# One transpose per block for the shares, two for z, four chunks of rows, and a new order of the steps

### What does this kernel compute?

```python
# x: (8, 16, 16, 64)
f, g, v = xf @ Wf + bf, xf @ Wg + bg, xf @ Wh + bh
beta = softmax(einsum('bnd,bmd->bnm', g, f))
t = gamma * (einsum('bnm,bmd->bnd', beta, v) @ Wo + bo) + x
y = layernorm(t)
t = t + softmax(y @ y^T / 8) @ y
z = layernorm(t)
probs = softmax(z @ gate_w + gate_b)                 # 16 experts
top_probs, top_idx = top_k(probs, 2)                 # shares scaled to sum 1
dispatch = sum(one_hot(top_idx, 16) * top_probs)     # (tokens, 16)
hidden = silu(z @ w1[e]) * (z @ w2[e])               # every expert, hidden 128
out = t + sum over e of dispatch[:, e] * (hidden @ w3[e])
```

### Which lines change?

The four tiles of shares are transposed at once as one 128 x 64 tile, so that `dT` has tile and expert on its 64 partitions. The z transposes take both images at a time, so that the second image's z lies in the lower partitions of the bank and is moved by a copy of its own. The load of the rows has four chunks of two pairs with a semaphore each, in place of chunks of two and six pairs. PLAN is a new order of the same steps, and HELD gives other delays for pairs.

```diff
@@ -122,7 +122,7 @@
         share = sb("share", [P, ALL, 2])
         hot = sb("hot", [P, 2, ALL, E])
         disp = sb("disp", [P, ALL, E])
-        dT = sb("dT", [E, 2, N])
+        dT = sb("dT", [T * E, 2, P])
         dd = sb("dd", [P, 2, PAIRS, N])
         w12 = dd[:, 1].rearrange("p a n -> p (a n)").rearrange("p (e h) -> p e h", e=E)
 
@@ -223,8 +223,7 @@
         acc_ok = sem("acc_ok")
 
         rows_out = sem("rows_out")
-        dd_first_in = [sem(f"dd_first_in{i}") for i in range(2)]
-        dd_rest_in = [sem(f"dd_rest_in{i}") for i in range(2)]
+        dd_in = [[sem(f"dd_in{i}_{q}") for q in range(PAIRS // 2)] for i in range(2)]
         stored = [sem(f"stored{i}") for i in range(2)]
 
         block = ctx.enter_context(nc.Block())
@@ -282,20 +281,20 @@
 
 
         PLAN = """
-            xT0 b_hi0 w_T0 w_in0 w_hi0 xs_lo0 xT1 xT2 w_lo0 b_lo0 xT3 xs_lo1 xs_lo2 f0 xs_lo3 f_lo0 w12_hi0 f1
-            f2 f_lo1 g0 g1 f_lo2 g_lo0 v0 g2 g_lo1 g_lo2 f3 f_lo3 v1 g3 w12_hi1 g_lo3 w12_hi2 v_add0 v_add1
-            w12_lo0 v2 wo0 v3 w12_lo1 v_add2 s0 w12_lo2 s1 v_add3 max0 w12_hi3 max1 s2 maxT0 s3 max2 max3 maxT1
-            max_lo0 maxT2 max_lo1 maxT3 sT0 sT1 oT0 oT1 o00 w12_lo3 max_lo2 max_lo3 o0_den0 o0_mult0 o0_add0 o01
-            o0_den1 o0_mult1 sT2 o0_add1 bn10 var10 bn11 eps10 var11 eps11 yc0 yc1 y0 sT3 oT2 oT3 o02 o0_den2
-            o0_mult2 o03 yT0 y1 o0_den3 o0_mult3 o0_add2 o0_add3 bn12 yT1 bn13 var12 eps12 yc2 var13 sc0 eps13
-            y2 yc3 sc1 ctx0 yT2 y3 ctx1 yT3 ctx_den0 sc2 sc3 ctx_mult0 ctx_add0 bn20 var20 eps20 zc0 ctx_den1 z0
-            zT0 ctx2 ctx_mult1 ctx_add1 z_lo0 lg0 bn21 var21 lg_add0 top0 index0 gap0 E eps21 route0 E ctx3 E
-            zc1 z1 rows0 E E ctx_den2 ctx_den3 ctx_mult2 ctx_add2 E bn22 zT1 ctx_mult3 ctx_add3 E z_lo1 E var22
-            E E lg1 lg_add1 E top1 eps22 zc2 index1 E E gap1 E E z2 bn23 E route1 var23 E E rows1 E E zT2 z_lo2
-            E E lg2 lg_add2 eps23 E E top2 E index2 E E gap2 route2 E zc3 z3 E rows2 E zT3 E E z_lo3 E lg3 E
-            lg_add3 E E top3 E E index3 E E E E E gap3 E route3 E E E E E rows3 E E E E E E E E E E E E E E E
+            xT0 xT1 w_T0 w_in0 b_hi0 xs_lo0 w_hi0 w_lo0 b_lo0 xT2 xs_lo1 f0 xs_lo2 f_lo0 f1 f_lo1 g0 g_lo0 g1
+            xT3 xs_lo3 g_lo1 f2 v0 f_lo2 g2 f3 v1 f_lo3 g_lo2 w12_hi0 v_add0 w12_lo0 w12_hi1 v_add1 g3 v2 v_add2
+            g_lo3 v3 s0 w12_hi2 s1 v_add3 w12_hi3 s2 max0 w12_lo1 max1 s3 maxT0 max2 max_lo0 w12_lo2 maxT1 max3
+            max_lo1 maxT2 max_lo2 sT0 maxT3 sT1 wo0 oT0 max_lo3 oT1 o00 w12_lo3 o0_den0 o0_mult0 o0_add0 o01 sT2
+            bn10 o0_den1 o0_mult1 var10 sT3 eps10 o0_add1 bn11 var11 yc0 y0 oT2 eps11 yc1 oT3 o02 o0_den2 yT0 y1
+            o03 o0_mult2 o0_den3 o0_add2 o0_mult3 bn12 var12 o0_add3 yT1 sc0 eps12 sc1 yc2 ctx0 bn13 var13 ctx1
+            eps13 ctx_den0 y2 ctx_mult0 yT2 yc3 ctx_add0 y3 yT3 bn20 sc2 var20 eps20 ctx_den1 zc0 z0 ctx_mult1
+            ctx2 zT0 sc3 ctx_add1 z_lo0 lg0 bn21 lg_add0 top0 var21 index0 gap0 E E eps21 route0 E ctx3 zc1
+            rows0 z1 E E ctx_den2 ctx_mult2 ctx_den3 E zT1 ctx_mult3 ctx_add2 ctx_add3 E bn22 var22 z_lo1 E bn23
+            E E E lg1 lg_add1 top1 E index1 eps22 E E zc2 E gap1 z2 E route1 E E rows1 E zT2 var23 z_lo2 E E
+            eps23 lg2 E E E lg_add2 top2 zc3 E index2 E gap2 E route2 z3 E rows2 E E zT3 E E z_lo3 E lg3 E
+            lg_add3 top3 E E E E E index3 E E E gap3 E route3 E E E E E rows3 E E E E E E E E E E E E E E E E
             """
-        HELD = {0: 1, 1: 1, 2: 2, 3: 2, 4: 2, 5: 1, 7: 2}
+        HELD = {0: 2, 1: 1, 3: 1, 4: 2, 5: 2}
 
         def steps():
             for word in PLAN.split():
@@ -373,7 +372,7 @@
             for b in range(BLOCKS):
 
                 sp.wait_ge(dT_ok, b + 1)
-                sp.dma_start(d_dram[b], dT[:, b % 2, :]).then_inc(rows_out, 16)
+                sp.dma_start(d_dram[b].rearrange("e (t n) -> t e n", t=T), dT[:, b % 2, :]).then_inc(rows_out, 16)
                 sp.wait_ge(rows_out, 16 * (b + 1))
                 if b == 1:
 
@@ -382,10 +381,11 @@
 
                     sp.wait_ge(xo_ok, pth(b - 2, PAIRS - 1))
                 rows = d_dram[b].rearrange("(p two) n -> two p n", two=2)
-                for pairs, loaded in ((slice(0, 2), dd_first_in), (slice(2, PAIRS), dd_rest_in)):
+                for q in range(PAIRS // 2):
+                    pairs = slice(2 * q, 2 * q + 2)
                     for half in range(2):
                         sp.dma_start(dd[HALF * half:HALF * half + HALF, b % 2, pairs, :],
-                                     rows[half, pairs].partition_broadcast(HALF)).then_inc(loaded[b % 2], 16)
+                                     rows[half, pairs].partition_broadcast(HALF)).then_inc(dd_in[b % 2][q], 16)
                 if b >= 2:
                     store(b - 2)
             store(BLOCKS - 2)
@@ -502,14 +502,16 @@
                                              bias=score_bias[:, 0:1], scale=SCORE_SCALE).then_inc(e1_ok[i], 1)
                 if step == "zT":
                     act.wait_ge(zT_ready, b + 1)
-                    split(zs[:, b], zT_bank[b], z_hi_ok)
+                    for i in range(IPB):
+                        last = nc.scalar.activation(zs[0:HALF, b, img(i)], zT_bank[b][rows64(i), 0:TOK], ACT.Copy)
+                    last.then_inc(z_hi_ok, 1)
                 if step == "rows":
 
                     act.wait_ge(dT_ready, b + 1)
                     if b >= 2:
 
                         act.wait_ge(rows_out, 16 * (b - 1))
-                    nc.scalar.activation(dT[:, b % 2, :], dT_bank[0:E, :], ACT.Copy).then_inc(dT_ok, 1)
+                    nc.scalar.activation(dT[:, b % 2, :], dT_bank[0:T * E, 0:P], ACT.Copy).then_inc(dT_ok, 1)
 
             def expert(b, e):
                 act.wait_ge(h1_ready, nth(b, e))
@@ -680,7 +682,10 @@
                                             ALU.mult).then_inc(done, 1)
                 if step == "z_lo":
                     dve.wait_ge(z_hi_ok, b + 1)
-                    lo_part(zs[HALF:P, b], zT_bank[b], zs[:, b]).then_inc(zs_ok, 1)
+                    for i in range(IPB):
+                        last = nc.vector.tensor_tensor(zs[HALF:P, b, img(i)], zT_bank[b][rows64(i), 0:TOK],
+                                                       zs[0:HALF, b, img(i)].bitcast(F32), ALU.subtract)
+                    last.then_inc(zs_ok, 1)
                 if step == "lg_add":
                     lb = lg_bank[b]
                     dve.wait_ge(lg_ready, b + 1)
@@ -741,16 +746,14 @@
             def weigh(b, p):
 
                 dve.wait_ge(o_ready, pth(b, p))
+                if p % 2 == 0:
+                    dve.wait_ge(dd_in[b % 2][p // 2], 32 * (b // 2 + 1))
                 if p == 0:
-                    dve.wait_ge(dd_first_in[b % 2], 32 * (b // 2 + 1))
                     if b >= 2:
 
                         dve.wait_ge(fold_ready, b - 1)
                     dst = acc[:, b % 2]
                 else:
-                    if p == 2:
-                        dve.wait_ge(dd_rest_in[b % 2], 32 * (b // 2 + 1))
-
                     if p >= 3:
                         dve.wait_ge(acc_ok, ath(b, p - 2))
                     elif b >= 1:
@@ -878,8 +881,8 @@
                     if b >= 1:
 
                         pe.wait_ge(dT_ok, b)
-                    for t in range(T):
-                        last = nc.tensor.transpose(zT_bank[b][0:HALF, col(t)], tile_ln(b, t), ident[:])
+                    for j in range(JT):
+                        last = nc.tensor.transpose(zT_bank[b][:, col(j)], ln[:, b, j, 1:1 + IPB * C], ident[:])
                     last.then_inc(zT_ready, 1)
                 if step == "lg":
                     pe.wait_ge(zs_ok, b + 1)
@@ -906,9 +909,8 @@
                         pe.wait_ge(e1_ok[1], BLOCKS)
                     else:
                         pe.wait_ge(zs_ok, b + 1)
-                    for t in range(T):
-                        last = nc.tensor.transpose(dT_bank[0:E, col(t)], disp[:, b * T + t, :], ident[:])
-                    last.then_inc(dT_ready, 1)
+                    nc.tensor.transpose(dT_bank[0:T * E, 0:P], disp[:, tiles(b), :].rearrange("p t e -> p (t e)"),
+                                        ident[:]).then_inc(dT_ready, 1)
 
             def pair_out(b, p):
 
```

### What does the profiler show before the change?

One profiled execution on the slowest core, in us unless ns is written; L12 is line 12 of the kernel. 1 busy time (PEld: TensorE's weight loads), 2 busy tenths in 40 slices (PEclk: granted clock), 3 DMA queues, 4 the chain that ended last, 5 costly groups with the idle time before them and its releaser, 6 DMA issues.

```text
span 163.5 us, 2445 instructions
## 1 busy us (share of the span) xinstructions
PE 149.9 (92%) x772; PEld 99.9 (61%) x772; DVE 121.4 (74%) x368; ACT 69.7 (43%) x120; POOL 57.2 (35%) x55
## 2 busy tenths in 40 slices
PE   2799598999989999995999997999999999999992
PEld 1557486787869875570756745466474375484452
DVE  6563999198877998966969789786689865765661
ACT  3527735552657462441544225344342263343300
POOL 3004593013520400444193343533244363333630
PEclk9999758999999999999999999999999999999998
DMA  2246650000000008960049900896000006991001
GB/s 67 67 122 200 196 127 4 0 0 0 4 0 0 0 10 184 209 124 2 0 118 204 197 8 8 213 205 127 4 0 2 0 8 163 194 196 30 0 0 32
DMA packets 13952, 12.37 MB, mean 76 GB/s; under 512 B 3636, under 2 KB 9780, under 8 KB 13940
## 3 DMA queue, kind: packets, MB, share of 16 engines
q1 hardware_dynamic: 13780, 12.22, 33.3%
q10 hardware_dynamic: 160, 0.00, 0.1%
HBM read 11.56 MB, written 0.66 MB: 75 GB/s over the span
## 4 chain that ended last, share of the span: by engine, by line
PE 55%; DVE 16%; DMA 11%; SPq 6%; issue 4%; POOL 3%; ACT 2%; DVEq 0%; POOLq 0%
PE bank L774 53%; DMA dd<-dispatch_rows 8%; DVE neg_max L626 3%; DMA dd<-in_L_ffn_w_dram 2%; DVE xo L759 2%; DVE ln L679 2%; DMA dispatch_rows<-dT 1%; DVE ks L605 1%; POOL rstd L424 1%; DVE qs L586 1%; SPq L336 1%; SPq L363 1%; SPq L387 1%; PE bank L882 1%; DVE stats L659 1%
## 5 line engine op out<-in xcount | busy, mean ns | idle before, releaser
L519 ACT ACTIVATE sil<-bank 128x512 f32<-128x512 f32 x64 | 38.2, 596 | 57.4 <-PE bank L774 54.1
L738 DVE TENSOR_TENSOR probs<-sil,bank 128x512 f32<-128x512 f32 x64 | 43.3, 683 | 16.3 <-ACT sil L519 15.7
L774 PE MATMUL bank<-zs,w_hi 128*128 128x512 f32 x128 | 53.8, 420 | 0.4 <-DVE probs L738 0.4
L439 POOL TENSOR_TENSOR acc<-acc,xo 128x512 f32<-128x512 f32 x26 | 33.7, 1295 | 56.9 <-DVE xo L759 56.3
L774 PE MATMUL bank<-zs,w_lo 128*128 128x512 f32 x128 | 50.5, 394 | 0.0
L774 PEld LDWEIGHTS bank<-zs,w_hi 128*128 128x128 f32 x128 | 24.1, 188 | 18.2 <-issue 11.4
L774 PE MATMUL bank<-probs,w_sb 128*64 128x512 f32 x128 | 31.6, 606 | 1.8 <-DVE xo L759 1.7
L774 PEld LDWEIGHTS bank<-zs,w_lo 128*128 128x128 f32 x128 | 24.2, 189 | 3.9
L759 DVE TENSOR_TENSOR xo<-bank,dd 128x512 f32<-128x512 f32 x28 | 19.1, 686 | 3.7 <-DMA dd<-dispatch_rows 2.2
L774 PEld LDWEIGHTS bank<-probs,w_sb 128*64 128x64 f32 x128 | 7.8, 135 | 17.4 <-issue 12.3
L419 POOL TENSOR_TENSOR w_lo<-dd,w_hi 128x1024 fp32r<-128x1024 f32 x4 | 9.5, 2405 | 13.8 <-ACT w_hi L481 13.8
(11 more groups left out here) (111 smaller groups left out, 181.2 us busy)
## 6 DMA issues: line engine op xcount, KB each, us to landing
dd<-dispatch_rows SPq DMA_DIRECT2D x8, 768.0 KB, 10.4
dd<-in_L_ffn_w_dram SPq DMA_DIRECT2D x16, 128.0 KB, 3.0
dd<-dispatch_rows SPq DMA_DIRECT2D x8, 256.0 KB, 4.0
x_sb<-in_x_dram SPq DMA_DIRECT2D x4, 128.0 KB, 2.3
w_sb<-in_L_ffn_w_dram SPq DMA_DIRECT2D x1, 512.0 KB, 4.1
out_dram<-t SPq DMA_DIRECT2D x8, 64.0 KB, 6.4
dispatch_rows<-dT SPq DMA_DIRECT2D x4, 32.0 KB, 1.6
wo_aug<-in_L_conv_Wo_dram SPq DMA_DIRECT2D x2, 2.0 KB
```

The source lines that it names most:

```text
L439: nc.gpsimd.tensor_tensor(acc[:, b % 2], acc[:, b % 2], xo[:, p % 2, :], ALU.add).then_inc(acc_ok, 1)
L519: nc.scalar.activation(sil[:, e % 2, :], h1_bank[e % 2][:], ACT.Silu).then_inc(sil_ok, 1)
L738: nc.vector.tensor_tensor(hid[:, e % HIDS, :], sil[:, e % 2, :], h2_bank[e % 2][:], ALU.mult).then_inc(hid_ok, 1)
L774: return nc.tensor.matmul(out_, lhsT, rhs, start=start, stop=stop)
```

### How fast was the old version?

| | before |
|---|---|
| median of 3 runs | 164.62 us |
| profiled execution: time, span | 165.4 us, 163.5 us |
| TensorE matmul busy | 149.9 us (92%), 772 instructions |
| VectorE busy | 121.4 us (74%), 368 instructions |
| ScalarE busy | 69.7 us (43%), 120 instructions |
| GpSimd busy | 57.2 us (35%), 55 instructions |
| granted TensorE clock, mean | 0.975 |
| chain that ended last, by engine | PE 55%, DVE 16%, DMA 11%, SP queue 6% |

### Faster or slower?

New time over old: 0.971, so faster.

The changed kernel takes 159.47 us (median of 4 runs, 159.27 to 159.78), the kernel before 164.88 us (4 runs, 163.45 to 165.87). The ratio is 0.971, 95% interval 0.967 to 0.976: 5.4 us less. The profiled execution took 159.31 us with a span of 157.5 us.

A forecast was written before the change was run, and what follows sets the result against it. After the first 27 us TensorE was taken as the limit. Transposes 2.1, rows 1.7 and start 1.6 us summed to 5.4 us; 4.6 us was kept for small new waits, forecasting 160.0 us, range 157.3 to 163.2 us.

The forecast's parts named there:

- allowance of 0.8 us: Whole kernel: small waits brought by the new order and pair delays; 4.6 us kept of the 5.4 us sum.
- TensorE's stream sets the time behind the start: After the first 27 us, to 160.5 us: what leaves TensorE's queue leaves the time; relieving only another engine does not.
- The transposes, put at 2.1 us: Shares and z on TensorE: fewer transposes save about 0.33 and 0.2 us per block, 2.1 us over four blocks.
- these copies off the path: z copies on ScalarE and VectorE: two narrower ones each, a little dearer, but claimed to lie off the path.
- The rows in chunks, put at 1.7 us: Block 0's second load of rows: with four chunks TensorE's 1.7 us wait through the weighted product should vanish.
- The start, put at 1.6 us: Start: expert weights' first split placed behind f and g runs ScalarE and VectorE up to 3 us earlier; 1.6 us counted.

### Why was the prediction right in its total, and where its steps failed?

The forecast was 160.0 us from a sum of 5.4 us less an allowance of 0.8 us; measured were 159.47 us and 5.4 us. The total held, but two of its three terms stood on conditions that it did not name, the third was smaller in the changed kernel than alone, and a gain that it did not have made up for the rest. That the total came so close is in part luck. It also has the spread of the kernel before in it: that kernel's median was 164.88, 164.36 and 164.12 us in three groups of runs.

**The main cause is the new order of steps; it works only with the rows of shares in four chunks, and half of its gain only with the shorter transposes.** With everything else as changed but the old order the kernel took 163.25 us, so the order is worth 3.8 us of the 5.4. The order alone, on the kernel before, took 167.72 us against 164.36 us: a loss of 3.4 us. Order and chunks together, with the old transposes, took 161.66 us. So once the rows come in four chunks (163.49 us), the new order by itself gives 1.8 us, the new transposes by themselves 0.2 us, and both together 4.0 us (159.47 us): 2.0 us belong to neither alone. The new order asks for block 0's third pair of rows at 69.3 us instead of 73.0 us; with six pairs in one load VectorE stood 3.35 us and TensorE 3.44 us there.

**TensorE's stream sets the time behind the start: right for the new order, not for the old.** The prediction read from the chain of the kernel before that what leaves TensorE's queue leaves the time. But between 27.4 and 160.5 us that chain is TensorE's matmuls for 89.5 of 133.1 us only; the rest is VectorE, GpSimd and the rows. In the changed kernel the chain from 50 us to the last matmul is TensorE alone, without a wait. In the old order with the new transposes and chunks it still ran through VectorE and GpSimd before the last z (89.4 to 99.0 us) and through VectorE before the last block's shares (121.4 to 125.1 us), and TensorE waited 2.8 us in all after 45 us.

**The transposes, put at 2.1 us: right in size, under that condition.** Taking them away from the changed kernel costs 2.2 us (161.66 us). Per block the shares went from 0.44 to 0.54 us in the chain down to 0.11 to 0.23 us, z from 0.44 us (0.56 and 0.63 us in the kernel before) to 0.22 us. On top of the chunks in the old order they gave 0.2 us (163.49 to 163.25 us), because TensorE then waited for z: 2.0 us instead of 1.4 us, and 0.4 us more for the two narrower copies (together 0.77 us on ScalarE where one took 0.59 us, and 0.86 us on VectorE where one took 0.68 us). The prediction added the term as if it held in any order. It also put these copies off the path; for block 0 they are on it, in the changed kernel's chain from 48.4 to 50.1 us, and TensorE waits 0.7 us for them, with the old transposes 0.3 us. The Trainium skill (page "TensorE: Matmul & The Clock Gate", section "Part 4: PE-mode transpose") gives about 275 ns for one transpose of 128x128 bf16 in a kernel; the trace agrees with a median of 272 ns, here for f32 and for 64 and 128 columns of stationary operand alike. What a transpose costs in the stream is less: 0.11 us from one to the next.

**The rows in chunks, put at 1.7 us: mis-sized, and the wrong question.** Alone they took away the wait of 1.7 us at TensorE and gave 0.9 us in the medians (163.49 against 164.36 us). A likely reason is that the wait is not the same in every run. It was read from a run of 165.4 us, one of the longest, in which a load of block 0's rows took 13.1 us; in the profiled runs of three other kernels with two chunks it took 11.3, 11.3 and 12.7 us. The kernel before spread over 2.6 us in 13 runs, and its shortest (163.33 us) was as short as the kernel with only the chunks changed. All four kernels with four chunks keep within 0.24 to 0.51 us, all four with two chunks spread over 1.6 to 3.3 us. That the load is what varies fits this and is not shown, as each kernel has one trace. The new transposes alone gave 0.9 us too (163.5 us, an interval that includes no change), and chunks and transposes together in the old order 0.9 us (163.25 against 164.12 us). The step that failed is that the chunks' worth was read from the wait that they end. Their larger worth is what they allow: in the new order they make 6.1 us (167.72 to 161.66 us). The two traces hold 4.5 us of this: TensorE goes on at 75.33 instead of 72.38 us, and the next 22 matmuls take 7.16 instead of 5.59 us at the lower clock behind the hole. The prediction did not consider that the new delays ask for the rows earlier.

**The start, put at 1.6 us: right for that one move, about 1 us in the changed kernel.** Moving only the first split of w1 and w2 behind the last f brought the first expert's first matmul forward from 51.40 to 49.78 us and gave 1.6 us in the medians (162.76 against 164.36 us; the four runs scatter from 160.33 to 163.66 us, so the size is loose). In the changed kernel that matmul starts at 50.60 us: 0.8 us earlier than in the kernel before, and 1.2 us earlier than with only the old order put back (51.82 us). In the changed kernel TensorE waits 0.8 us for an exponential and 0.7 us for the copies of z just before it.

**What the sum lacked** is the larger piece of the order's 3.8 us, 2.6 us behind the start: the new order brings z early enough that, behind the first expert, TensorE's waits for z (1.4 us) and for a hidden product, VectorE's product of silu and second projection (0.4 us), are gone. That is 1.8 us; the other 0.8 us is not traced to a wait. Instead of that gain the prediction had a loss of 0.8 us for "small waits" of the new order; in the traces TensorE waits 1.5 us after 45 us in the changed kernel, all of it before the first expert, and 2.8 us with the old order. The missed gain makes up for what the chunks (0.9 for 1.7 us) and the start (about 1 for 1.6 us) gave less, which is why the total came out.

Open: which of the moved steps, and how much the delays of the pairs by themselves, bring z early was not separated. The order and transposes without the chunks were not run. Why three runs of the order alone took 1.6 to 2.2 us more than the one with a trace is not known.

### What carries over to other kernels?

Ask of a wait not only what ending it gives, but what order of work it forbids: a load in finer pieces gave 0.9 us in the old schedule and 6.1 us in the one that used it. And ask whether the profiled run is a typical one before a wait is priced from it: here the wait of 1.7 us came from one of the longest runs. A shorter instruction on the engine that seems to be the limit gives its time only where no other chain (here a small routing and normalization on VectorE and GpSimd) ends just behind it. So read the chain and the waits of the engine, not its busy share, which was 92% in both kernels. Measure a bundle's parts by taking one away from the whole as well as by adding one to the old: for the transposes the two gave 2.2 and 0.9 us, for the order 3.8 us of gain and 3.4 us of loss. Two parts that gave 1.8 and 0.2 us by themselves gave 4.0 us together.

### What did the hardware show?

A hole of 3.44 us at TensorE cost more than itself. In the kernel with the order alone, the granted clock was 1.00 before it, 0.66 as a mean of the 5 us after it, and 1.00 again; eight matmuls of pairs took 2.81 us there and 1.94 us elsewhere. Of the two levels, 1.2 and 2.4 GHz, the lower (0.50) held from 76.3 to 79.3 us, and from 75.3 to 76.3 us the mean was 0.86, so the clock fell only after TensorE had started again at 75.33 us. The same 22 matmuls took 7.16 us there and 5.59 us in the kernel with four chunks, which had no hole: 1.6 us for the clock on top of the hole. The Trainium skill (page "TensorE: Matmul & The Clock Gate", section "Part 1: The HAM clock gate") says that an idle TensorE falls to 1.2 GHz; the trace agrees, with the fall behind the hole. The kernel before has no such hole in its start; there a wait of 1.64 us before 18.99 us, with TensorE busy for 3.2 of the 5 us from 15 to 20 us, has a granted clock of 0.50 behind it, from 20 to 24 us.

In the changed kernel a lower mean clock did not go with a longer time: its four runs had mean granted clocks of 0.986, 0.994, 0.995 and 1.0 and took 159.31, 159.63, 159.78 and 159.27 us. In the first of them, the profiled one, the low stretch lies in the start (0.74 from 8 to 12 us, 0.84 from 12 to 16 us), where TensorE later waits for VectorE anyway.

A transpose with 16, 64 or 128 columns of stationary operand shows the same 272 or so ns (286 ns median for the one of 64 in the changed kernel). In TensorE's stream four of 16 columns hold 0.44 to 0.54 us and one of 64 holds 0.11 to 0.23 us, so packing four into one saves nearly three of them.
